# Attention maxima of four heads in four 32-row tiles and one VectorE instruction

## The diff under test

The four heads of a group are placed at different partitions of the stacks, so that the high part of head j lies on rows 32j to 32j+31 in both stacks. A maxima unit is now four matmuls over 32 rows each (the high parts alone), at four row positions, into four banks; one VectorE instruction reduces all four. The causal masks of a unit follow later, after the products or the sums. The scores have two banks instead of three. Units stand at most two to a step. The maxima of a chunk become rows by one matmul and one copy, and four DMAs put them into the stack. VectorE sets the unused rows of head 3 to zero at the start, the stacks are loaded by four times as many DMAs, and the normalization takes two halves in two steps. The load of q and the first loads are changed as that of k.

```diff
-    BR, XR, PR = 3, 3, 3
-    ROWM = 3 * HD
+    BR, PR = 2, 3
+    PLACE = ((0, 1, 2), (1, 2, 0), (2, 0, 1), (3, 1, 2))
+    ROW_AT = (3 * HD, 3 * HD, 3 * HD, 0)
+    KROWS = (3 * HD + 1, 3 * HD + 1, 3 * HD + 1, P)
+    K_PART, Q_PART = (0, 1, 0), (0, 0, 1)
...
     def units(s, c):
-        return [(s, c, t, j, b) for t in range(TC) for j in range(HG) for b in range(c + 1)]
+        return [(s, c, t, n) for t in range(TC) for n in range(c + 1)]
     NMX = 2 * sum(len(units(0, c)) for c in range(NC))
-    AHEAD = 44
+    AHEAD = 8
     BEFORE = (units(0, 0) + units(0, 1))[:AHEAD]
     TODO = [x for s in range(3) for c in range(NC) for x in units(s, c)][AHEAD:AHEAD + NMX]
     PLAN = [[] for _ in ROUND]
     ROWS_AT = [[] for _ in ROUND]
-    for s, first, end in ((0, 0, START[0, 3] - 3), (1, START[0, 3] - 3, START[1, 3] - 2),
-                          (2, START[1, 3] - 2, len(ROUND) - 2)):
-        todo = [x for x in TODO if x[0] == s]
+    PHASES = [(lambda x: x[:2] == (0, 1), 0, START[0, 1] - 2), (lambda x: x[:2] == (0, 2), START[0, 1] - 2, START[0, 2] - 2),
...
+              (lambda x: x[:2] == (0, 3), START[0, 2] - 2, START[0, 3] - 2),
+              (lambda x: x[0] == 1, START[0, 3] - 2, START[1, 3] - 2), (lambda x: x[0] == 2, START[1, 3] - 2, len(ROUND) - 2)]
+    for belongs, first, end in PHASES:
+        todo = [x for x in TODO if belongs(x)]
         for n, x in enumerate(todo):
             at = first + n * (end - first) // len(todo)
             PLAN[at].append(x)
-            if x[2:] == (TC - 1, HG - 1, x[1]):
-                ROWS_AT[at + 1].append(x[:2])
-                assert s == 2 or at + 1 < START[x[:2]]
+            if x[2:] == (TC - 1, x[1]):
+                ROWS_AT[at + 2].append(x[:2])
+                assert x[0] == 2 or at + 2 < START[x[:2]]
...
-        mx_ps = [ctx.enter_context(nc.psum_tensor(f"mx_ps{n}", [P, C], F32)) for n in range(XR)]
+        mx_ps = ctx.enter_context(nc.psum_tensor("mx_ps", [P, HG, C], F32))
...
+                for n in range(3):
                     sp.wait_ge(step_done, progress + 2 * PACE * n)
                     sp.sem_inc(stack_free, 1)
-                    sp.dma_start(k_st[s][n * HD:(n + 1) * HD, :, :],
-                                 io["qk_parts"][bass.ds(g + KT, 1), part].rearrange("a (j d) s -> d (a j) s", j=HG))\
-                      .then_inc(k_loaded[s], 16)
-                    part = (0, 0, 1)[n]
+                    for j in range(HG):
+                        rows = PLACE[j][n] * HD
+                        sp.dma_start(k_st[s][rows:rows + HD, j:j + 1, :],
+                                     io["qk_parts"][bass.ds(g + KT, 1), K_PART[n], j * HD:(j + 1) * HD, :]
+                                     .rearrange("a d s -> d a s")).then_inc(k_loaded[s], 16)
...
                 def rows(s, c):
+                    n = ROW_ORDER.index((s, c))
                     act.wait_ge(sc_ready, u * NENTRY + entry[0] + 2)
-                    for j in range(HG):
-                        nc.scalar.copy(q_st[s % 2][ROWM:ROWM + 1, j, c * C:(c + 1) * C],
-                                       sc_ps[entry[0] % BR][j * HD:j * HD + 1, :]).then_inc(rows_read, 1)
+                    act.wait_ge(rows_loaded, u * (64 * 2 * NC) + 64 * n)
+                    nc.scalar.copy(rows16[:, :], sc_ps[entry[0] % BR][0:HG * TC, 0:P]).then_inc(rows_read, 1)
                     entry[0] += 1
+                def send_rows(s, c):
+                    act.wait_ge(rows_read, u * (2 * NC) + ROW_ORDER.index((s, c)) + 1)
+                    row_out(s, c)
...
                 for at, (s, c, k) in enumerate(ROUND):
+                    for row in ROWS_AT[at]:
+                        rows(*row)
...
+                        if j == 0:
+                            for row in ROWS_AT[at]:
+                                send_rows(*row)
...
+            def row_out(s, c):
+                for j in range(HG):
+                    act.dma_start(q_st[s % 2][ROW_AT[j]:ROW_AT[j] + 1, j, c * C:(c + 1) * C],
+                                  rows16[j * TC:(j + 1) * TC, :]).then_inc(rows_loaded, 16)
...
+            for s in range(2):
+                for stack in (k_st[s], q_st[s]):
+                    nc.vector.memset(stack[0:HD, HG - 1, :], 0.0).then_inc(zeros_set, 1)
...
-            def maxima(todo, units_before, chunks_before):
-                chunks = 0
-                for n, (s, c, t, j, b) in enumerate(todo):
-                    dve.wait_ge(mx_ready, units_before + n + 1)
-                    nc.vector.reduce_max(max_part[:, t * HG + j, b:b + 1],
-                                         mx_ps[mx_bank[0] % XR][:, 0:bank_width(c, t, b)], X).then_inc(mx_free, 1)
-                    mx_bank[0] += 1
-                    if (t, j, b) == (TC - 1, HG - 1, c):
-                        dve.wait_ge(mx_free, units_before + n + 1 + MX0 + XR)
-                        nc.vector.reduce_max(row_max[:, :], max_part[:, :, 0:c + 1], X).then_inc(row_max_done, 1)
-                        chunks += 1
-                        dve.wait_ge(row_max_done, chunks_before + chunks)
-                        nc.vector.tensor_scalar(max16[:, :], row_max[:, :], 1.0 / M_UNIT, None, ALU.mult)\
-                          .then_inc(max16_done, 1)
+            def maximum(x, unit, chunks_before):
+                s, c, t, n = x
+                dve.wait_ge(mx_ready, unit + 1)
+                nc.vector.reduce_max(max_part[:, :, t, n], mx_ps[:, :, 0:bank_width(c, t, n)], X).then_inc(mx_free, 1)
+                if (t, n) == (TC - 1, c):
+                    dve.wait_ge(mx_free, unit + 2)
+                    nc.vector.reduce_max(row_max[:, :], max_part[:, :, :, 0:c + 1].rearrange("p j t n -> p (j t) n"), X)\
+                      .then_inc(row_max_done, 1)
+                    dve.wait_ge(row_max_done, chunks_before + 1)
+                    nc.vector.tensor_scalar(max16[:, :], row_max[:, :], 1.0 / M_UNIT, None, ALU.mult)\
+                      .then_inc(max16_done, 1)
...
-                for at in range(len(ROUND) + DELAY):
-                    todo = PLAN[at] if at < len(ROUND) else []
-                    for part in range(KT):
-                        a, b = len(todo) * part // KT, len(todo) * (part + 1) // KT
-                        maxima(todo[a:b], u * NMX + AHEAD + unit + a, u * (2 * NC) + 1 + sum(map(len, ROWS_AT[:at + 1])))
-                        for s, c in START:
-                            if at == START[s, c] + STEPS[c] + DELAY - 1:
-                                normalize(s, c, part)
-                        for n in PIECES_AT[at] if at < len(ROUND) and part % 2 == 0 else []:
-                            decode(u, n, part // 2)
-                    unit += len(todo)
-            mx_bank = [0]
-            maxima(BEFORE, 0, 0)
+                for at in range(len(ROUND) + DELAY + 1):
+                    pieces = PIECES_AT[at] if at < len(ROUND) else []
+                    for n in pieces:
+                        decode(u, n, 0)
+                    for x in PLAN[at] if at < len(ROUND) else []:
+                        maximum(x, u * NMX + unit, u * (2 * NC) + chunks)
+                        unit += 1
+                        chunks += x[2:] == (TC - 1, x[1])
+                    for s, c in START:
+                        half = at - (START[s, c] + STEPS[c] + DELAY - 1)
+                        if half in (0, 1):
+                            normalize(s, c, 2 * half)
+                            normalize(s, c, 2 * half + 1)
+                    for n in pieces:
+                        decode(u, n, 1)
...
-            def unit_scores(x, bank, free):
-                s, c, t, j, b = x
-                w = bank_width(c, t, b)
+            def unit_scores(x, free):
+                s, c, t, n = x
+                w = bank_width(c, t, n)
                 q0 = c * C + t * P
                 pe.wait_ge(mx_free, free)
-                last = nc.tensor.matmul(mx_ps[bank][:, 0:w], q_st[s % 2][0:ROWM, j, q0:q0 + P],
-                                        k_st[s % 2][0:ROWM, j, b * C:b * C + w], start=True, stop=(b < c))
-                if b == c:
-                    last = nc.tensor.matmul(mx_ps[bank][:, w - P:w], keep["identb"][:, :],
-                                            keep["mask_qk"][:, :], start=False, stop=True)
-                last.then_inc(mx_ready, 1)
+                for j in range(HG):
+                    rows = slice(j * HD, (j + 1) * HD)
+                    last = nc.tensor.matmul(mx_ps[:, j, 0:w], q_st[s % 2][rows, j, q0:q0 + P],
+                                            k_st[s % 2][rows, j, n * C:n * C + w], start=True, stop=(n < c),
+                                            tile_position=(j * HD, 0))
+                if n < c:
+                    last.then_inc(mx_ready, 1)
+            def mask_units(todo):
+                for s, c, t, n in todo:
+                    if n == c:
+                        w = bank_width(c, t, n)
```

(134 more changed lines are left out.)

22 lines of the change are left out of this document (13 added, 9 removed).

## The program it belongs to

```python
x = L0_attn_x                                   # (1, 2048, 512), H = 16 heads of 32
mod = (_silu(c) @ wmod).reshape(1, 6, 1, -1)    # sa, ca, ga, sb, cb, gb; ga, gb clamped away from 0
h = _layernorm(x) * (1 + ca) + sa
q, k, v = heads(split(h @ w_qkv + b_qkv))
attn = einsum('bhqd,bhkd->bhqk', q, k) / sqrt(32)
attn = softmax(where(causal, attn, -inf))
x = x + ga * (einsum('bhqk,bhkd->bhqd', attn, v) @ w_out + b_out)
h = _layernorm(x) * (1 + cb) + sb
y = (silu(gate(h)) * up(h)) @ w_down            # weights unpacked from 4 bits
x = x + gb * y / rms(y)
```

## Baseline

| | before |
|---|---|
| time, median of 3 | 1269.45 us (1268.33 to 1269.83) |
| the profiled execution: time, span | 1268.19 us, 1266.6 us |
| granted TensorE clock, mean | 0.96 |
| TensorE busy | 1122.7 us (89%) |
| VectorE busy | 895.4 us (71%) |
| ScalarE busy | 567.2 us (45%) |
| maxima: matmuls (684), their masks (286), VectorE maxima (684) | 237.9, 65.6, 388.4 us |
| products and sums on TensorE | 150.9 and 149.9 us |
| scores (640), exponentials (640) | 182.7 and 305.9 us |
| reciprocals of 128 columns (64), product with them, each | 935 ns, 692 ns |

### One profiled run, no edit

The page is one execution under the profiler, slowest core; times in us unless marked ns, Lnnn a source line. Parts: engine busy times, 40 slices in busy tenths (PEclk is TensorE's granted clock), DMA queues, the critical chain, the costliest instruction groups (busy, mean ns, idle before and its releaser), DMA issues. The chain is left out here.

```text
span 1266.6 us, 21814 instructions
## 1 busy us (share of the span) xinstructions
PE 1122.7 (89%) x6906; PEld 524.0 (41%) x6906; DVE 895.4 (71%) x1522; ACT 567.2 (45%) x1068; POOL 265.3 (21%) x249
## 2 busy tenths in 40 slices
PE   1999986999999999899999999946999898898895
PEld 1777762333233332233323323224455455455453
DVE  6555476897769865588777886436787877877764
ACT  3122210555656566455565556611434514524632
POOL 4000002100322111100033111101423543443343
PEclk8999995999999999899999999977999999999998
DMA  7323248320114300132021421013100101010000
GB/s 260 130 108 108 83 154 188 83 81 1 56 41 118 99 25 21 41 78 73 5 63 58 112 77 33 13 59 139 45 1 34 66 3 34 29 38 0 12 23 33
DMA packets 46058, 83.02 MB, mean 66 GB/s; under 512 B 3587, under 2 KB 23555, under 8 KB 45827
## 3 DMA queue, kind: packets, MB, share of 16 engines
q1 hardware_dynamic: 36452, 50.66, 13.8%
q0 software_dynamic: 5328, 21.11, 5.4%
q10 hardware_dynamic: 4176, 9.97, 2.2%
HBM read 57.86 MB, written 23.86 MB: 65 GB/s over the span
## 5 line engine op out<-in xcount | busy, mean ns | idle before, releaser
L812 DVE TENSOR_REDUCE max_part<-mx_ps 128x1 f32<-128x512 f32 (+3 forms) x684 | 388.4, 600 | 156.1 <-PE mx_ps L873 82.9
L763 ACT ACTIVATE prob<-sc_ps 128x512 f32<-128x512 f32 (+3 forms) x640 | 305.9, 533 | 246.5 <-PE sc_ps L937 139.5
L873 PE MATMUL mx_ps<-k_st,q_st 96*128 96x512 f16 (+3 forms) x684 | 237.9, 365 | 25.0 <-DMA q_st<-qk_parts 13.0
L1398 DVE SCALAR_TENSOR_TENSOR gu<-d_ps,sc,gu 128x512 f32<-128x512 f32 x264 | 192.0, 748 | 69.6 <-PE d_ps L1552 64.6
L937 PE MATMUL sc_ps<-q_st,k_st 97*128 97x512 f16 (+3 forms) x640 | 182.7, 352 | 8.5 <-issue 3.2
L873 PEld LDWEIGHTS mx_ps<-k_st,q_st 96*128 96x128 f16 x684 | 63.7, 98 | 294.4 <-DVE max_part L812 241.6
L956 PE MATMUL y_ps<-prob,v_g 128*32 128x512 f32 (+3 forms) x1280 | 150.9, 543 | 0.8 <-ACT y L752 0.5
L968 PE MATMUL sum_ps<-prob,ones 128*32 128x512 f32 (+3 forms) x1280 | 149.9, 539 | 0.0
L1248 ACT ACTIVATE gu<-a_ps,sc 128x512 f32<-128x512 f32 x88 | 60.5, 687 | 152.7 <-PE a_ps L1552 126.6
L1551 PE MATMUL d_ps<-h_hi_c,w_gu 128*128 128x512 f16 x264 | 102.4, 388 | 23.6 <-DVE gu L1398 23.2
L1566 PE MATMUL acc_ps<-h_hi,w_dn 128*128 128x512 f32 x176 | 97.4, 553 | 3.7 <-POOL h_lo L1200 3.7
(11 more groups left out here) (163 smaller groups left out, 1499.0 us busy)
## 6 DMA issues: line engine op xcount, KB each, us to landing
packed<-in_packed POOLq DMA_DIRECT2D x24, 352.0 KB, 3.3
qk_parts<-qs SPq DMA_DIRECT2D x32, 256.0 KB, 2.1
mod_w<-in_wmod ACTq DMA_DIRECT2D x6, 1024.0 KB, 6.8
k_st<-qk_parts SPq DMA_DIRECT2D x12, 512.0 KB, 4.8
q_st<-qk_parts SPq DMA_DIRECT2D x12, 512.0 KB, 5.0
v_g<-v_rows SPq DMA_DIRECT2D x5, 1024.0 KB, 5.5
xs<-in_x SPq DMA_DIRECT2D x4, 1024.0 KB, 7.0
v_rows<-vf SPq DMA_DIRECT2D x16, 256.0 KB, 2.1
```

The costliest lines, as they stand in the source:

```text
L763: nc.scalar.activation(prob[:, at % PR, j, lo(c, k):C], sc_ps[entry[0] % BR][:, lo(c, k):C], ACT.Exp).then_inc(prob_ready, 1)
L812: nc.vector.reduce_max(max_part[:, t * HG + j, b:b + 1], mx_ps[mx_bank[0] % XR][:, 0:bank_width(c, t, b)], X).then_inc(mx_free, 1)
L873: last = nc.tensor.matmul(mx_ps[bank][:, 0:w], q_st[s % 2][0:ROWM, j, q0:q0 + P], k_st[s % 2][0:ROWM, j, b * C:b * C + w], start=True, sto ...
L1398: nc.vector.scalar_tensor_tensor(out=gu[:, o % 2, s, :], in0=d_ps[n % DB][:, :], scalar=sc_gu[:, s * IT + o, k:k + 1], in1=gu[:, o % 2, s, :],
```

## A guess before measuring

TensorE and VectorE were both taken to bound attention. Savings were offset by the serial chain: two rounds about +4 us, row DMAs and first loads cancelled by dropped copies, giving 1273 us, range 1236 to 1306.

## Timing with the edit

The edit cost 2.2% of the run time.

The kernel after the change takes 1295.83 us (median of 4, 1293.22 to 1300.77) against 1269.1 us: slower by the factor 1.0215, with a 95% interval of 1.0181 to 1.0249, or some 27 us. The profiled execution took 1297.48 us, its span is 1295.9 us against 1266.6 us, the mean granted clock 0.929 against 0.96.

The account below looks back on a forecast made before the run.

Parts of the forecast that it names:

- Both engines limit attention: Attention's 160 steps: TensorE looks full, but weight loads of its maxima also waited 177.1 us for VectorE in 480 us.
- the row tiles run side by side: Maxima matmuls on TensorE: four row tiles side by side spare about 0.6 us of a step, some 90 us in all.
- Four maxima in one take 2.28 us: Maxima on VectorE: four in one instruction take about 2.28 us instead of 2.74 us, about 70 us saved in all.
- A full unit's chain: Fill and maximum serial in one four-bank buffer: 2.9 us per full unit, against 2.8 to 3.1 us other TensorE work.
- the 22 dense steps of a round: The steps of a round holding 32 units: about 105 us after the change against about 95 us before.
- Diagonal units wait a further 0.9 us: Units with causal masks: they wait 0.9 us more because their masks follow the products.
- The 58 other steps of a round: 40 steps with one unit each: about 148 us against 146; last 18 steps: 56 against 66, about 10 us gained.
- Row DMAs and first loads: Maxima rows sent by DMA just before use, and four times as many first loads: a cost of 5 to 10 us.
- ScalarE's narrow copies: Copies ScalarE no longer makes: they give back about as much as the 5 to 10 us of added DMAs and loads.
- Two rounds: about +4 us: Both rounds of attention: dense-step losses and gains in the other steps net to about 4 us slower.
- The other side, 1225 us: Attention's chain hides behind other work, steps run at TensorE's 2.8 to 3.1 us, ending at 1225 us; chance of faster 0.40.
- The clock: First steps of a round: TensorE's lower granted clock causes the loss; restoring it gains 12 to 25 us; no chance given.

## Afterwards

### Why the prediction was right in direction and too small

**The outcome and its main causes.** The kernel went from 1269.1 to 1295.8 us. The maxima's own groups shrink (by 172.7 us of TensorE's busy time and 60.8 us of VectorE's), but in the two rounds of attention that buys only 19.5 us in the steps with at most one unit, and the dense steps lose 23.2 us. So the saving is cancelled (1), and two costs come on top (2 and 3).

1. *One buffer of four banks, so refill and maximum alternate.* In the dense steps (the first 22 of a round, counted from the first ones-matmul of one step to that of another) a unit takes 2.79 us (2.29 us of maximum, 0.50 us of waiting for the refill) where four separate maxima took 2.74 us. With the row DMAs issued by GpSimd, so that their cost is out of the way, the first 22 steps of a round still took 100.0 us against 88.4 us before, and the other steps 195.9 us against 205.7 us: +11.6 and -9.8 us, nothing left. With a quarter of the columns in each maximum the kernel took 1237.4 us, and with the buffer in two halves 1287.5 us. Of the 11.6 us, 10.4 lie in the first four steps (24.0 against 13.6 us), where other work is short, seven units stand and the masks come late; in the 18 steps behind them the loss is 1.2 us (76.0 against 74.8 us), in line with 2.79 against 2.74 us a unit. With the quarter of the columns the first four steps took 16.0 us instead of 23.3 us, with the causal masks issued right behind the row tiles 20.9 us, with the two halves 22.4 us. How much of them the new plan of the units costs, no run isolates.
2. *ScalarE held for 2.4 us in the steps that place rows, with only two score banks behind it.* With the four DMAs issued by GpSimd the two rounds together took 15.4 us less in the profiled executions. The whole kernel took 1292.6 us, 3.2 us less and not clear of noise, because step 0 came 2.2 us and the next phase 5.7 us later; the 15.4 us may be some 4 us too large, as the two profiled executions lie further apart than the medians. The kernel before with two score banks and nothing else took 1288.3 us, ratio 1.0153: its four narrow copies hold ScalarE for 2.38 us in just such steps. That the hold costs more with two banks is shown in the kernel before; the changed kernel was not run with a third score bank.
3. *The start.* The first maxima matmul starts at 204.1 us instead of 198.6 us; it waits for the last of 24 DMAs of the first columns, issued one after another from 191.6 us on, where 6 were. Step 0 comes 6.7 us later. This is read from the two traces, no run isolates it:

```profile
191.58 1.82 SPq L615 DMA_DIRECT2D k_st<-qk_parts  x4
...
204.06 0.29 PE L910 MATMUL mx_ps<-k_st,q_st 32*128 32x128 f16 x4 [18.69 <-DMA q_st<-qk_parts]
```

The sum of the profiled executions: 6.7 (start) + 15.4 (ScalarE held) + 23.2 (dense steps) - 19.5 (the other steps) + 0.1 (between the rounds) + 3.4 (tail, not from the change) = 29.3 us.

**Point by point.**

- *Both engines limit attention, and the row tiles run side by side, which spares 0.6 us a step.* Right: four take 0.32 us instead of about 0.88 us, and twelve steps with one unit each fit into 40 us where eleven did.
- *Four maxima in one take 2.28 us.* Right: 2.289 us.
- *A full unit's chain is 2.9 us against 2.8 to 3.1 us of other TensorE work, and the 22 dense steps of a round take 105 us against 95 us.* Right in mechanism, low in size: the kernel before takes 88.4 us, not 95, and the changed one 103.5 us, 15 us more instead of 10. The prediction treats the 22 steps alike; the first four carry 9.7 of the 15 us. Of the 103.5 us, 3 to 4 us a round belong to the row DMAs of steps 3, 11 and 23 (100.0 us without them).
- *Diagonal units wait a further 0.9 us for their masks.* They do, but most of it lies beside other work: with the masks issued right behind the row tiles the first four steps gained 2.4 us and the kernel's time did not move.
- *The 58 other steps of a round gain 8 us (148 against 146, and 56 against 66).* Right as a sum, though the kernel before takes 205.7 us for them and not 212: they gain 9.8 us where ScalarE was not held. The split was wrong: the steps with one unit each gained most of it (steps 24 to 62: 134.6 against 143.0 us), the last 17 only 2.3 us (53.8 against 56.1 us).
- *Row DMAs and first loads cost 5 to 10 us, and ScalarE's narrow copies give back about as much.* This is the step that failed. The copies had held ScalarE for 2.37 us a time at little cost, with three score banks. Issuing four DMAs holds it for 2.45 us, so nothing came back, and with two banks TensorE felt it: 15.4 us, beside 6.7 us at the start. The prediction named neither the two banks nor the issue time. That term was set to about 0 and measured about 22 us (15.4 + 6.7), about the whole gap between 1273 and 1296 us.
- *Two rounds: about +4 us.* With the rows issued by GpSimd they took 3.6 us more than before (295.9 + 296.1 - 2 x 294.2 us), from the same two terms as forecast, each somewhat larger.
- *The other side, 1225 us, if the chain hides behind other work.* It did not; a kernel with the chain cut short reached 1237 us.

That the direction came out is worth little as evidence: it stood at 0.52 against 0.40, for a forecast of +4 us, and most of the measured +27 us comes from the term that had been set to nothing. The range, 1236 to 1306 us, held the result near its upper end.

The clock was a rival that looked strong in the trace: 0.54 and 0.80 in the windows 220 to 240 and 240 to 260 us, where the kernel before had 0.80 and 1.00. With every score matmul of the dense steps issued twice the second window came back to 1.00, and the first four steps gained 1.8 and 0.6 us net of the extra work. With the buffer in two halves the clock was lower still (0.70 in the second window) and the dense steps were 4 us shorter. So the low clock goes with TensorE's waiting and does not set the pace.

### What to carry to other kernels

When banks are merged into one wide buffer, work out the period of the chain (refill, wait, read, wait) before counting the saved busy time: a 2.29 us reader with a 0.50 us refill is no faster than four readers of 0.68 us with three banks in turn. Look first at the steps with the least other work, since nothing hides the chain there. Look at who pays for the banks: the bank taken from the scores had been covering a 2.4 us absence of ScalarE, and taking it alone cost nearly 20 us. Before a DMA is issued from an engine that is in the inner loop, multiply the issue time by the number of DMAs and find the queue of banks that must bridge it.

### What the runs showed of the hardware

Each DMA of 1 KB issued by ScalarE held it for 0.58 us (median of 68), four of them for 2.45 us, and the second exponential of the step started only behind them although its scores were there. Issued by GpSimd, the same DMAs took it 0.51 us each. The Trainium skill, "DMA: Bandwidth & Descriptors", section "Issuing engines are not separate DMA queues", says that the sequencer time to initiate a DMA is usually small relative to the DMA itself. For these small row DMAs the traces do not bear that out: issued by GpSimd they landed 1.9 us after their issue began (median), so 0.5 to 0.6 us of issue is a good quarter of the whole, and four issues in a row are longer than one such DMA.

A maximum over four banks in one instruction ran at the speed of the single ones: 684 ns for 512 columns, and 1225, 1758 and 2289 ns for 1024, 1536 and 2048. That is 532 ns for each further 512 columns and about 160 ns beside them, so one instruction for four saved 0.45 us (4 x 684 - 2289 ns).
